# Region masks inside the pick products, x loaded channel-first, bf16 maxima

## The chip, the cores and the metric

The kernel runs on all 8 cores of one Trainium2 chip. Each core takes 4 of the 32 images, as two pairs of images (pair 0 and pair 1, written `.0` and `.1` behind the name of a phase), and no core speaks to another. The metric is the device time of the slowest core, in microseconds, and the median of several runs is given. A core has these engines: PE (TensorE: matrix products; PEld is its weight load), DVE (VectorE), ACT (ScalarE), POOL (GpSimd) and SP (SyncE, which here only issues DMAs). Each works through its own list in order and waits on semaphores.

## The reference, cut to what matters

```python
x = x + local(group_norm(x))            # 8x8 windows, shifted by 4
t = tokens(x)
t = t + causal(layer_norm(t))           # full causal attention, 256 tokens an image
t = t + experts(layer_norm(t))          # 8 experts, the best two by softmax gates

def local(x):                           # 16 heads of 16 channels
    q, k, v = windows(roll(x)) @ Wq.T, ... @ Wk.T, ... @ Wv.T + bv
    logits = unit(q) @ unit(k).T * exp(min(logit_scale, log 100)) + 16 * sigmoid(bias)
    logits = where(region_of_query != region_of_key, -inf, logits)
    return roll_back(softmax(logits) @ v @ Wo.T + bo)
```

Group normalization takes mean and variance over all tokens of an image and 8 neighbouring channels. Rolling the image by 4 leaves some windows with tokens from opposite edges. Such tokens lie in up to four regions of a window, and a token attends only to tokens of its own region. The softmax does not change when one number is subtracted from all logits of a row, so the number only has to be near the largest one.

## The kernel before, in words

A pair of images is 512 tokens, handled as four tiles of 128 tokens (two windows each), and 256 channels, as two halves of 128. The lists `ORDER` (line 84) fix for every engine the sequence of phases; a phase is a name such as `Ws2` and a pair. `run` in each engine's block says what a phase does. The products write into three PSUM buffers `pb` of 1,024 columns in turn (`BUF`), and into two small ones, `p6` and `p7`. A precise product is made of three: high by high, high by low and low by high (`high_low`, line 1005), for which the weights `w_raw` are split into `w_h` (ACT, line 445) and `w_l` (DVE, line 661).

The phases which matter here:

- G1 turns x (tokens on partitions) so that channels are on partitions: eight PE transposes for each pair (line 1051). ACT copies the result to `gn_c` (lines 480 and 483) and DVE takes statistics of it (line 670). G2a and G2b average them over 8 channels with `avg` on PE (line 1137) and form the scale, ACT taking the inverse root (lines 450, 452) and writing the normalized x (line 490). G3x splits it (DVE, lines 800 and 802), G3a to G3d project it to q, k and v.
- P1, P2 and P3 are the splits of the weight chunks: ACT rounds, DVE subtracts. A chunk is a column range of one half of the input channels.
- T1 and T2 begin the table of position biases.
- M0 to M3 form rough local scores in bf16, of which DVE takes the maximum of each row and head into `cm` (line 947). Mr turns `cm` on PE with an identity (line 1297) into `p6`, ACT writes it negated to `c_neg` (line 575). LM1r and LM2r do so with the causal maxima `lm` (line 1260).
- Ws0 to Ws3 (one for each tile) form the precise local scores: four products of 512 columns put the region mask into all four banks (`reg_k`, `reg_q`, line 1312), 16 "picks" subtract the maxima (line 1319: a constant 0/1 matrix over 16 rows of `c_neg`), then 48 small products add q by k (line 1328). ACT takes the exponential (line 612). Wv multiplies with v, Wt and WOt turn and WOp projects.
- L1n to LOp are the causal attention (S and V its scores and values), E1n to X7 the experts.
- `FILL` (line 126) lists phases before which PE makes spare products of 512 columns (`keep_warm`, line 1024), which nobody reads.

SP's loads are on one queue in this order: x of pair 0, two weight chunks, x of pair 1, eight constants, the other chunks (lines 368 to 375). ACT's queue has the identity and `avg` (lines 433, 434), POOL's five small loads.

Of the kernel before, what the change touches and what calls it, by code (L numbers as in the profile page):

```python
# [70 lines left out]
def places(tp):  # L71
# [3 lines left out]
    for w, wr, wc, rows, cols, r0, c0 in pieces(tp):  # L75
# [10 lines left out]
        G1.0 G2a.0 G2b.0 G1.1 T1.0 G3a.0 G2a.1 T2.0 G2b.1 G3b.0 G3c.0 G3d.0 G3a.1 G3b.1 T3.0 T4.0 T6.0 G4q.0 G4k.0 G3c.1  # L86
        G3d.1 M0.0 M1.0 M2.0 M3.0 Mr.0 Ws0.0 G4q.1 G4k.1 Ws1.0 M0.1 Wv0.0 M1.1 M2.1 Ws2.0 Wv1.0 Ws3.0 M3.1 Wt0.0 Mr.1
        Wt1.0 Wv2.0 Wv3.0 Wt2.0 Wt3.0 WOt.0 Ws0.1 WOp.0 Ws1.1 Wv0.1 Ws2.1 L1t.0 Wt0.1 Wv1.1 Ws3.1 L2.0 Wt1.1 Wv2.1
        LM1a.0 LM1b.0 Wv3.1 Wt2.1 Wt3.1 LM1c.0 WOt.1 LM2a.0 LM1r.0 S10.0 LM2b.0 V10.0 S11.0 LM2c.0 WOp.1 S12.0 V11.0
        S13.0 V12.0 LM2r.0 V13.0 S20.0 LT1.0 S21.0 V20.0 S22.0 V21.0 L1t.1 S23.0 V22.0 V23.0 L2.1 LT2.0 LM1a.1 LM1b.1  # L90
# [5 lines left out]
        G1.0 P1.0 G2b.0 G1.1 G3a.0 G2b.1 T2.0 G3b.0 G3c.0 G3d.0 T2x.0 G3n.0 G3a.1 G3b.1 G4q.0 G4k.0 G3c.1 G3d.1 G4o.0
        Mr.0 G3n.1 Ws0.0 G4q.1 G4k.1 Ws1.0 G4o.1 Wv0.0 Ws2.0 Ws3.0 Wv1.0 Mr.1 Wv2.0 Wv3.0 P2.0 WOt.0 Ws0.1 Ws1.1 L1n.0
        Wv0.1 Ws2.1 L1t.0 Wv1.1 Ws3.1 L2.0 Wv2.1 Wv3.1 WOt.1 LM1r.0 S10.0 S11.0 S12.0 Q1a.0 S13.0 L1n.1 LM2r.0 Q1b.0
        S20.0 S21.0 S22.0 L1t.1 S23.0 Q2a.0 P3.0 Q2b.0 L2.1 LM1r.1 LOt.0 S10.1 S11.1 LM2r.1 S12.1 E1n.0 S13.1 Q1a.1
# [3 lines left out]
        G1.0 G2a.0 G2b.0 P1.0 G3x.0 G1.1 T1.0 G2a.1 G2b.1 T0.0 G3x.1 G3a.0 T2.0 G3b.0 G3c.0 G3d.0 G3s.0 G3n.0 T3.0 T4.0
        T5.0 G3a.1 G3b.1 G4b.0 G4l.0 G4q.0 G3c.1 G3d.1 M0.0 M1.0 M2.0 M3.0 G3s.1 G3n.1 Ws0.0 G4b.1 G4q.1 G4l.1 M0.1 M1.1
        M2.1 Ws1.0 Ws2.0 M3.1 Ws3.0 Wt0.0 Wt1.0 Wt2.0 Wt3.0 WOt.0 Ws0.1 P2.0 WOp.0 L1n.0 Ws1.1 L1t.0 Ws2.1 Wt0.1 Wt1.1
        L2.0 Ws3.1 LM1a.0 LM1b.0 Wt2.1 Wt3.1 LM1c.0 WOt.1 LM2a.0 LM2b.0 LM2c.0 WOp.1 L1n.1 LT1y.0 L1t.1 L2.1 LT2y.0
# [1391 lines left out]
```

## Time and profile before

| what | value |
|---|---|
| median of 3 runs | 291.78 us (289.97, 291.78, 304.92) |
| the profiled execution's own time | 289.4 us |
| its span, core 1 | 287.6 us (cores 281.9 to 287.6) |
| PE busy | 243.7 us (85%), 3,250 products |
| DVE busy | 183.2 us (64%) |
| ACT busy | 120.7 us (42%) |
| granted TensorE clock, core 1, mean | 0.964 |

Busy time is not the limit by itself: an engine that waits for nobody can be idle. What sets the end is read from the chain of waits, which goes back from the last instruction to whatever released it. The granted clock is a share of full speed; in a stretch where it is 0.50, PE runs at 1.2 GHz, and at 1.00 at 2.4 GHz. 7.93 of the 8.56 MB move on SP's and ACT's queues, most of it in the first 27 us.

### The profile page before, as it was taken

The numbers are of one execution on the slowest core, as the hardware profiler recorded it, in microseconds if no ns is written. First come the engines' busy times: TensorE is split into PE (matmuls) and PEld (weight loads), VectorE is DVE, ScalarE is ACT, GpSimd is POOL, SyncE is SP. The second block draws the span as 40 slices with busy tenths as digits, with TensorE's granted clock in tenths as the row PEclk, the third lists the DMA queues.
The fourth block names the chain that finished last, engine by engine and source line by source line (L and its number), as shares of the span: only waits on it lengthen the run. The fifth ranks groups of instructions, "written<-read, shape, count | busy, mean of one in ns | idle before, by whom it ended". The sixth has DMA issues, their size and how long they took to land.

```text
span 287.6 us, 7433 instructions; the slowest of 8 cores (281.9 to 287.6 us)
## 1 busy us (share of the span) xinstructions
PE 243.7 (85%) x3250; PEld 180.1 (63%) x3250; DVE 183.2 (64%) x408; ACT 120.7 (42%) x232; POOL 4.8 (2%) x14
## 2 busy tenths in 40 slices
PE   0479989889876996978989989878989999799995
PEld 0357876466654764856548668534756778568684
DVE  2385889597451498068847412599841597878975
ACT  1455839277345545560343788403466410110000
POOL 4000000000000000000000002000000000000000
PEclk9999999779978899995999999999999999999999
DMA  6896004000000000000000000000000000000101
GB/s 114 239 249 233 2 0 149 2 2 2 5 2 2 0 6 2 2 0 2 2 0 3 2 2 2 0 0 2 2 3 2 0 2 18 21 18 0 36 22 36
DMA packets 5840, 8.56 MB, mean 30 GB/s; under 512 B 1844, under 2 KB 4784, under 8 KB 5552
## 3 DMA queue, kind: packets, MB, share of 16 engines
q1 hardware_dynamic: 5360, 7.93, 9.8%
q8 instruction: 26, 0.43, 0.6%
q10 hardware_dynamic: 288, 0.13, 0.3%
q0 software_dynamic: 160, 0.02, 0.1%
q14 instruction: 6, 0.05, 0.1%
HBM read 7.03 MB, written 1.05 MB: 28 GB/s over the span
## 4 chain that ended last, share of the span: by engine, by line
PE 57%; DVE 25%; ACT 8%; DMA 4%; issue 4%; SPq 0%; DVEq 0%; ACTq 0%
PE p L1012 23%; DVE lm L941 5%; DMA w_raw<-in_w_all 4%; DVE res L722 4%; PE p L1388 3%; PE p L1051 3%; PE p L1030 3%; PE p L1406 3%; PE p L1377 3%; PE p L1328 2%; ACT split_buf L594 2%; DVE cm L947 2%; ACT ring L612 2%; PE p L1312 2%; PE p L1247 2%
## 5 line engine op out<-in xcount | busy, mean ns | idle before, releaser
L722 DVE SCALAR_TENSOR_TENSOR res<-p,gates,res 128x256 f32<-128x256 f32 x64 | 30.8, 483 | 6.7 <-PE p L1012 4.1
L594 ACT ACTIVATE split_buf<-p 128x768 f32<-128x768 f32 x32 | 24.2, 810 | 22.0 <-PE p L1388 20.5
L941 DVE TENSOR_REDUCE lm<-p 128x4 f32<-128x1024 f32 (+1 forms) x24 | 28.0, 1219 | 6.5 <-PE p L1247 6.3
L1012 PE MATMUL p<-w_h 128*128 128x512 f32 x64 | 25.8, 404 | 1.5 <-DVE res L722 1.5
L1012 PE MATMUL p<-w_h,s_h 128*128 128x256 f32 (+1 forms) x80 | 25.3, 317 | 1.8 <-issue 1.8
L612 ACT ACTIVATE ring<-p 64x512 f32<-64x512 f32 x32 | 19.0, 593 | 18.7 <-PE p L1328 18.3
L1012 PE MATMUL p<-w_h,w_l 128*128 128x512 f32 x64 | 25.0, 391 | 0.0
L1012 PE MATMUL p<-w_l,w_h 128*128 128x512 f32 x64 | 24.9, 390 | 0.0
L1012 PE MATMUL p<-w_l,s_h 128*128 128x256 f32 (+1 forms) x80 | 24.8, 310 | 0.0
L1012 PE MATMUL p<-w_h,s_l 128*128 128x256 f32 (+1 forms) x80 | 24.7, 309 | 0.0
L1012 PEld LDWEIGHTS p<-w_h,s_h 128*128 128x128 f32 x80 | 15.6, 194 | 3.6 <-issue 2.3
L1012 PEld LDWEIGHTS p<-w_l,s_h 128*128 128x128 f32 x80 | 15.6, 195 | 0.9
L1012 PEld LDWEIGHTS p<-w_h,s_l 128*128 128x128 f32 x80 | 15.5, 194 | 0.7
L1237 PE MATMUL p<-causal_q,identb 128*128 128x256 bf16 (+1 forms) x48 | 11.3, 334 | 5.5 <-DVE lm L941 2.9
L1012 PEld LDWEIGHTS p<-w_h 128*128 128x128 f32 x64 | 12.0, 188 | 4.8 <-DVE res L722 2.3
L1406 PE MATMUL p<-split_buf,lv 128*17 128x256 f32 (+1 forms) x256 | 13.1, 328 | 1.3 <-ACT split_buf L594 1.3
L1051 PE MATMUL p<-ident,qkf 128*128 128x128 f32 x64 | 9.7, 301 | 5.3 <-DVE qkf L702 3.5
L982 DVE TENSOR_TENSOR ring<-ring,ebias 128x512 f32<-128x512 f32 x16 | 10.6, 687 | 5.1 <-ACT ring L612 5.1
L1012 PEld LDWEIGHTS p<-w_h,w_l 128*128 128x128 f32 x64 | 12.0, 188 | 2.7
L1012 PEld LDWEIGHTS p<-w_l,w_h 128*128 128x128 f32 x64 | 12.0, 188 | 2.2
L947 DVE TENSOR_REDUCE cm<-p 128x8 f32<-128x512 f32 x16 | 10.0, 685 | 3.8 <-PE p L1285 3.8
L989 DVE RECIPROCAL rw<-p 128x16 f32<-128x16 f32 x8 | 2.0, 255 | 15.8 <-PE p L1358 15.8
(241 smaller groups left out, 507.1 us busy)
## 6 DMA issues: line engine op xcount, KB each, us to landing
w_raw<-in_w_all SPq DMA_DIRECT2D x4, 512.0 KB, 9.5
w_raw<-in_w_all SPq DMA_DIRECT2D x2, 1024.0 KB, 11.9
res<-in_x_nat SPq DMA_DIRECT2D x2, 512.0 KB, 4.1
out<-res SPq DMA_DIRECT2D x8, 128.0 KB, 1.7
oT<-in_x_win SPq DMA_DIRECT2D x1, 512.0 KB, 6.2
ring<-in_x_win SPq DMA_DIRECT2D x1, 512.0 KB, 12.7
pick<-in_c_pick SPq DMA_DIRECT2D x1, 128.0 KB, 4.9
ident<-in_c_ident ACTq DMA_DIRECT2D x1, 64.0 KB, 6.4
```

The source lines that it names most:

```text
L594: act.activation(ring_l[:, 2 * (m % 2) + s], pb[b][:].rearrange("p (h c) -> p h c", h=2)[:, :, 0:384], ACT.Exp).then_inc(free[b], 1)
L612: o = act.activation(ring[own, t % 2, 512 * s:512 * s + 512].rearrange("p (n q) -> p n q", q=NW), pb[b][own, :].rearrange("p (n c) -> p n ...
L722: v.scalar_tensor_tensor(res[i][:, t, :], pb[b][:, D * k:D * k + D], gates[i][:, 4, t, e:e + 1], res[i][:, t, :], ALU.mult, ALU.add).then_ ...
L941: v.tensor_reduce(dst, src, AX.X, ALU.max).then_inc(free[b], 1)
L947: v.tensor_reduce(cm[i][:, t, 8 * s:8 * s + 8].rearrange("p (j h) -> p j h", j=2), pb[b][:].rearrange("p (j c) -> p j c", j=2)[:, :, 0:256 ...
L982: v.tensor_tensor(pr, pr, ebias[:, 8 * s:8 * s + 8], ALU.mult).then_inc(S["c_prob"], 1)
L1012: o = pe.matmul(dst, lhs[a](k), rhs[b](k), start=first and n == 0, stop=n == len(terms) - 1, skip_group_check=not first)
L1030: pe.matmul(pb[b][:, 0:512], identb[:], causal_q[:].unsqueeze(1).to_broadcast([P, 4, P]), start=True, stop=True)
L1051: o = pe.transpose(pb[b][:, 512 * ct + P * t:512 * ct + P * t + P], src[:, t, P * ct:P * ct + P], ident[:])
L1237: pe.matmul(bank[-1].rearrange("p (h k) -> p h k", k=keys)[:, :, keys - P:keys], identb[:], causal_q[:].unsqueeze(1).to_broadcast([P, per, ...
L1377: pe.matmul(diagonals, identb[:], causal_k[:].unsqueeze(1).to_broadcast([P, 2, P]), start=True, stop=False, skip_group_check=True)
L1406: o = pe.matmul(dst, lv[i][:, 2 * blk + k0, head(m // 2, m % 2, j), :], ring_l[:, 2 * (m % 2) + j // 2, j % 2, c0:c1], start=k0 == 0, stop ...
```

## The change

**x.** The host lays x out with channels on partitions, and it is loaded straight into `gn_c`. Pair 0 comes in two halves: one as the first load of SP's queue, one as the second of ACT's, behind `avg`. The G1 work of PE and ACT is gone. PE's first wait is now for `identb` (the bf16 identity), loaded third on ACT's queue; `ident` is fourth.

**Weight chunks.** The first chunks have 768 columns instead of 1,024, and a new chunk pair holds columns 768 to 1,023 (the output projection of the local attention). P2 is now the split of that pair, early: behind G2b.0 on ACT and behind G3x.0 on DVE. The old P2 and P3 are P3 and P4.

**Masks.** `cm` has 20 columns a tile and is bf16. The last four are loaded: 32,768 where a token is not in region r. They are turned and negated together with the maxima, so that rows 16 to 19 of `c_neg` hold the mask of the queries. The constant `pick_k` has the keys' regions in these rows. The four mask products in each Ws are gone, and the picks contract over 20 rows.

**bf16 maxima.** `cm` and `lm` are bf16, and are turned with `identb`.

**Fill.** Ten spare products stand before G3a.0; all spare products now use `identb` alone.

```diff
-FILL = {("LM1b", 1): 8, ("LM1c", 1): 4, ("LM2a", 0): 12, ("M0", 1): 4, ("M1", 0): 2, ("S10", 0): 2, ("Ws0", 1): 6}
+FILL = {("G3a", 0): 10, ("LM1b", 1): 8, ("LM1c", 1): 4, ("LM2a", 0): 12, ("M0", 1): 4, ("M1", 0): 2, ("S10", 0): 2, ("Ws0", 1): 6}
...
-        cm = [sb(f"cm{p}", [P, NT, HEADS]) for p in range(PAIRS)]
-        lm = [sb(f"lm{p}", [P, NT, HEADS]) for p in range(PAIRS)]
+        cm = [sb(f"cm{p}", [P, NT, HEADS + REGIONS], BF16) for p in range(PAIRS)]
+        lm = [sb(f"lm{p}", [P, NT, HEADS], BF16) for p in range(PAIRS)]
...
-        W_CHUNKS = [(k, c) for c in ((0, 1024), (1024, 2048), (2048, 4096)) for k in range(CT)]
+        W_CHUNKS = [(k, c) for c in ((0, W_CO), (W_CO, W_LQK), (W_LQK, W_EXP), (W_EXP, W_ALL)) for k in range(CT)]
...
-            sp.dma_start(xw[0], x_win[0]).then_inc(DMA["xwin_loaded"][0], 16)
+            sp.dma_start(gn_c[0][:, 1], x_chan[0, 1]).then_inc(DMA["xchan_loaded"][0], 16)
...
-                    for dst, src in ((bv_c[:], bv), (bo_b[BIAS:P], bo.partition_broadcast(P - BIAS)), (odd_rows[:], c_odd), (reg_q[:], c_reg_q),
-                                     (reg_k[:], c_reg_k), (pick[:], c_pick), (two_q[:], c_two_q), (two_k[:], c_two_k)):
+                    for dst, src in ((bv_c[:], bv), (bo_b[BIAS:P], bo.partition_broadcast(P - BIAS)), (odd_rows[:], c_odd), (cm[0][:, :, HEADS:], c_reg),
+                                     (cm[1][:, :, HEADS:], c_reg), (pick_k[:], c_pick_k), (two_q[:], c_two_q), (two_k[:], c_two_k)):
...
+            act.dma_start(avg[:], c_avg).then_inc(avg_loaded, 16)
+            act.dma_start(gn_c[0][:, 0], x_chan[0, 0]).then_inc(DMA["xchan_loaded"][0], 16)
+            act.dma_start(identb[:], c_identb).then_inc(identb_loaded, 16)
             act.dma_start(ident[:], c_ident).then_inc(ident_loaded, 16)
-            act.dma_start(avg[:], c_avg).then_inc(avg_loaded, 16)
...
-                if phase == "G1":
-
-                    b, c = BUF["G1", i, 0]
-                    wait(act, full[b], c + 1)
-                    act.activation(gn_c[i][:, 0], pc[b][:, 0], ACT.Copy).then_inc(S["gn_raw"], 1)
-
-                    wait(act, S["v_step"], at("v_step", "G1", i, 2))
-                    act.activation(gn_c[i][:, 1], pc[b][:, 1], ACT.Copy).then_inc(S["gn_raw"], 1)
...
-                            o = pe.matmul(p6[32 * r:32 * r + HEADS, P * t:P * t + P], cm[i][:, t, :], ident[:],
+                            o = pe.matmul(p6[32 * r:32 * r + HEADS + REGIONS, P * t:P * t + P], cm[i][:, t, :], identb[:],
...
-                    a = P * (t % 2)
-                    for j in range(4):
-                        pe.matmul(bank[j], reg_k[:, a:a + P], reg_q[:, a:a + P].unsqueeze(1).to_broadcast([P, 4, P]),
-                                  start=True, stop=False, skip_group_check=True)
...
-                            rows = slice(32 * j, 32 * j + HEADS)
-                            pe.matmul(bank[j][:, P * m:P * m + P], pick[rows, m, :], c_neg[i][rows, P * t:P * t + P],
-                                      start=False, stop=False, skip_group_check=True)
+                            rows = slice(32 * j, 32 * j + HEADS + REGIONS)
+                            pe.matmul(bank[j][:, P * m:P * m + P], pick_k[rows, t % 2, m, :], c_neg[i][rows, P * t:P * t + P],
+                                      start=m == 0, stop=False, skip_group_check=True)
```

The beginning of PE's list before: G1.0, G2a.0, G2b.0, G1.1, T1.0, and the first projection of G3a.0.

```order
L1003 UNCONDITIONAL_BRANCH
L1051 MATMUL p<-ident,oT 128x128 x8
L1137 MATMUL p<-mg,avg 128x4
L1137 MATMUL p<-sm,avg 128x4
L1051 MATMUL p<-ident,ring 128x128 x8
L1087 MATMUL p<-res,qkf 128x225
L1012 MATMUL p<-w_h,s_h 128x512
```

The same place now:

```order
L987 UNCONDITIONAL_BRANCH
L1117 MATMUL p<-mg,avg 128x4
L1117 MATMUL p<-sm,avg 128x4
L1070 MATMUL p<-res,qkf 128x225
L1012 MATMUL p<-identb 128x512 x10
L996 MATMUL p<-w_h,s_h 128x512
L996 MATMUL p<-w_l,s_h 128x512
```

Both groups of eight transposes are gone, and ten spare products stand between T1 (`res<-p` of the table) and G3a.0.

DVE's list before, from the end of G2b.0: P1.0 (`w_l`), G3x.0, G1.1 and T1.0.

```order
L794 SCALAR_TENSOR_TENSOR sm<-sm 128x4
L661 TENSOR_TENSOR w_l<-w_raw,w_h 128x1024 x2
L800 CAST s_h<-ow 128x2x256
L802 TENSOR_TENSOR s_l<-ow,s_h 128x2x256
L800 CAST s_h<-ow 128x2x256
L802 TENSOR_TENSOR s_l<-ow,s_h 128x2x256
L670 BN_STATS st<-p 128x6 x4
L674 MEMSET carrier 128x1
L678 BN_AGGR mg<-st 128x2 x4
L739 TENSOR_SCALAR scale_b<-scale_b 128x16
```

And now, where the second `w_l` row is the new P2.0:

```order
L778 SCALAR_TENSOR_TENSOR sm<-sm 128x4
L652 TENSOR_TENSOR w_l<-w_raw,w_h 128x768 x2
L784 CAST s_h<-ow 128x2x256
L786 TENSOR_TENSOR s_l<-ow,s_h 128x2x256
L784 CAST s_h<-ow 128x2x256
L786 TENSOR_TENSOR s_l<-ow,s_h 128x2x256
L652 TENSOR_TENSOR w_l<-w_raw,w_h 128x256 x2
L659 BN_STATS st<-ring 128x6 x4
L661 MEMSET carrier 128x1
L663 BN_AGGR mg<-st 128x2 x4
L724 TENSOR_SCALAR scale_b<-scale_b 128x16
```

P1.0 has 768 columns, and P2.0 with 256 columns stands ahead of the statistics of pair 1.

PE's list before, from Mr.0 into Ws0.0, and its first score products (rows with `ak_h`, `aq_h`):

```order
L1297 MATMUL p<-ident,cm 16x128 x16
L1312 MATMUL p<-reg_q,reg_k 128x512 x4
L1319 MATMUL p<-neg,pick 128x128 x16
L1328 MATMUL p<-aq_h,ak_h 128x128 x4
L1328 MATMUL p<-aq_l,ak_h 128x128 x4
L1328 MATMUL p<-aq_h,ak_l 128x128 x4
```

And now:

```order
L1278 MATMUL p<-identb,cm 20x128 x16
L1296 MATMUL p<-neg,pick_k 128x128 x16
L1305 MATMUL p<-aq_h,ak_h 128x128 x4
L1305 MATMUL p<-aq_l,ak_h 128x128 x4
L1305 MATMUL p<-aq_h,ak_l 128x128 x4
```

The four products of 512 columns between the turned maxima and the picks are gone; the turn writes 20 rows instead of 16 for each quarter.

## Rows read from the trace of the kernel before

**Rows 1.** Chain of waits in order of time: start us, us, engine, tile, line.

```profile
19.59 4.02 PE p L1012 x12
...
54.30 1.94 PE p L1297 x32
...
56.27 0.60 ACT neg L575
...
59.01 1.24 DVE qkf L825
...
63.60 1.25 PE p L1312 x4
...
65.18 1.34 PE p L1328 x46
...
71.96 1.02 PE p L1312 x4
...
199.98 0.78 PE p L1260 x24
```

**Rows 2.** Stretches: from:to, length, PE busy (instructions), granted clock, DMA share, GB/s.

```profile
54.00:55.00 1.00, 0.70 (x16) 0.50 0.00 0
...
61.00:62.00 1.00, 1.00 (x7) 0.50 0.00 0
...
64.00:65.00 1.00, 1.00 (x24) 0.88 0.00 0
...
68.00:81.00 13.00, 10.96 (x390) 1.00 0.02 4
...
79.00:82.00 3.00, 1.64 (x39) 0.89 0.00 0
```

**Rows 3.** Timeline of the start: start us, us, engine, line, operation, [idle before <-releaser].

```profile
9.17 1.43 DVE L670 BATCH_NORM_STATS2 st<-p 128x6 f32<-128x256 f32 x4 [6.26 <-PE p L1051]
...
10.80 0.28 DVE L678 BATCH_NORM_AGGREGATE mg<-st 128x2 f32<-128x6 f32 x3
...
11.95 1.06 ACT L445 ACTIVATE w_h<-w_raw 128x1024 fp32r<-128x1024 f32 x1 [1.39 <-DMA w_raw<-in_w_all]
...
12.31 2.12 SPq L375 DMA_DIRECT2D w_raw<-in_w_all  x4
...
12.33 0.59 PE L1137 MATMUL p<-mg,avg 128*128 128x4 f32 x2 [3.20 <-DMA avg<-in_c_avg]
...
16.07 2.35 DVE L661 TENSOR_TENSOR w_l<-w_raw,w_h 128x1024 fp32r<-128x1024 f32 x2
...
16.73 1.11 PE L1087 MATMUL p<-res,qkf 2*128 2x225 f32 x2
...
20.47 1.42 DVE L670 BATCH_NORM_STATS2 st<-p 128x6 f32<-128x256 f32 x4
...
23.77 0.16 DVE L781 COPY sm<-p 128x4 f32<-128x4 f32 x1 [0.98 <-PE p L1137]
```

**Rows 4.** DMA issues: queue, count, KB each, median us to landing.

```profile
oT<-in_x_win SPq DMA_DIRECT2D x1, 512.0 KB, 6.2
...
avg<-in_c_avg ACTq DMA_DIRECT2D x1, 64.0 KB, 11.1
```

**Rows 5.** The third weight chunk's load alone, issued at 12.31.

```profile
DMA to landing us min/median/max: 6.0/6.0/6.0
```

**Rows 6.** Part 3 of the page: queues, packets, MB, share of 16 engines.

```profile
q1 hardware_dynamic: 5360, 7.93, 9.8%
...
q0 software_dynamic: 160, 0.02, 0.1%
```

**Rows 7.** Timeline of PE: two groups like the one at 19.59, their first products.

```profile
31.36 0.39 PE L1012 MATMUL p<-w_h,s_h 128*128 128x512 f32 x1
...
33.42 0.39 PE L1012 MATMUL p<-w_h,s_h 128*128 128x512 f32 x1
```

**Rows 8.** Groups by line, all of PE's picks: xcount, busy us and mean ns, idle before.

```profile
L1319 PE MATMUL p<-neg,pick 16*128 16x128 bf16 x128 | 3.2, 217 | 0.0
```

More of the change, by code:

```diff
@@ L85 @@
 "tensor": """
[L86 to L90, printed above, removed]
@@ L91 @@
-        LM1c.1 LM2a.1 LM2b.1 LM1r.1 LM2c.1 LOt.0 S10.1 LM2r.1 S11.1 LOp.0 V10.1 S12.1 V11.1 S13.1 V12.1 E1a.0 V13.1
-        S20.1 LT1.1 S21.1 E1b.0 S22.1 V20.1 V21.1 E1c.0 S23.1 X0.0 E2t.0 V22.1 V23.1 E2s.0 LT2.1 X1.0 LOt.1 X2.0 LOp.1
-        X3.0 X4.0 E1a.1 X5.0 E1b.1 X6.0 E1c.1 X0.1 X7.0 E2t.1 X1.1 E2s.1 X2.1 X3.1 X4.1 X5.1 X6.1 X7.1
+        G2a.0 G2b.0 T1.0 G3a.0 G2a.1 T2.0 G2b.1 G3b.0 G3c.0 G3d.0 G3a.1 G3b.1 T3.0 T4.0 T6.0 G4q.0 G4k.0 G3c.1 G3d.1
+        M0.0 M1.0 M2.0 M3.0 Mr.0 Ws0.0 G4q.1 G4k.1 Ws1.0 M0.1 Wv0.0 M1.1 M2.1 Ws2.0 Wv1.0 Ws3.0 M3.1 Wt0.0 Mr.1 Wt1.0
@@ new lines @@
+        Wv2.0 Wv3.0 Wt2.0 Wt3.0 WOt.0 Ws0.1 WOp.0 Ws1.1 Wv0.1 Ws2.1 L1t.0 Wt0.1 Wv1.1 Ws3.1 L2.0 Wt1.1 Wv2.1 LM1a.0
+        LM1b.0 Wv3.1 Wt2.1 Wt3.1 LM1c.0 WOt.1 LM2a.0 LM1r.0 S10.0 LM2b.0 V10.0 S11.0 LM2c.0 WOp.1 S12.0 V11.0 S13.0
+        V12.0 LM2r.0 V13.0 S20.0 LT1.0 S21.0 V20.0 S22.0 V21.0 L1t.1 S23.0 V22.0 V23.0 L2.1 LT2.0 LM1a.1 LM1b.1 LM1c.1
+        LM2a.1 LM2b.1 LM1r.1 LM2c.1 LOt.0 S10.1 LM2r.1 S11.1 LOp.0 V10.1 S12.1 V11.1 S13.1 V12.1 E1a.0 V13.1 S20.1 LT1.1
+        S21.1 E1b.0 S22.1 V20.1 V21.1 E1c.0 S23.1 X0.0 E2t.0 V22.1 V23.1 E2s.0 LT2.1 X1.0 LOt.1 X2.0 LOp.1 X3.0 X4.0
@@ L94 @@
+        E1a.1 X5.0 E1b.1 X6.0 E1c.1 X0.1 X7.0 E2t.1 X1.1 E2s.1 X2.1 X3.1 X4.1 X5.1 X6.1 X7.1
     """,
     "scalar": """
[L96 to L99, printed above, removed]
@@ L100 @@
-        E1a.0 Q1b.1 S20.1 S21.1 E1b.0 S22.1 E1c.0 Q2a.1 S23.1 E2t.0 Q2b.1 LOt.1 E1n.1 E1a.1 E1b.1 E1c.1 E2t.1
+        P1.0 G2b.0 P2.0 G3a.0 G2b.1 T2.0 G3b.0 G3c.0 G3d.0 T2x.0 G3n.0 G3a.1 G3b.1 G4q.0 G4k.0 G3c.1 G3d.1 G4o.0 Mr.0
+        G3n.1 Ws0.0 G4q.1 G4k.1 Ws1.0 G4o.1 Wv0.0 Ws2.0 Ws3.0 Wv1.0 Mr.1 Wv2.0 Wv3.0 P3.0 WOt.0 Ws0.1 Ws1.1 L1n.0 Wv0.1
+        Ws2.1 L1t.0 Wv1.1 Ws3.1 L2.0 Wv2.1 Wv3.1 WOt.1 LM1r.0 S10.0 S11.0 S12.0 Q1a.0 S13.0 L1n.1 LM2r.0 Q1b.0 S20.0
+        S21.0 S22.0 L1t.1 S23.0 Q2a.0 P4.0 Q2b.0 L2.1 LM1r.1 LOt.0 S10.1 S11.1 LM2r.1 S12.1 E1n.0 S13.1 Q1a.1 E1a.0
@@ L101 @@
+        Q1b.1 S20.1 S21.1 E1b.0 S22.1 E1c.0 Q2a.1 S23.1 E2t.0 Q2b.1 LOt.1 E1n.1 E1a.1 E1b.1 E1c.1 E2t.1
     """,
     "vector": """
[L103 to L106, printed above, removed]
@@ L107 @@
-        LM1a.1 LM1b.1 LM1c.1 LM2a.1 LM2b.1 LM2c.1 LOt.0 P3.0 LOp.0 E1n.0 E1a.0 LT1y.1 E1c.0 E2l.0 E2y.0 LT2y.1 X0.0 X1.0
-        LOt.1 X2.0 LOp.1 E1n.1 X3.0 X4.0 E1a.1 X5.0 X6.0 E1c.1 X0.1 E2l.1 X7.0 E2y.1 X1.1 X2.1 X3.1 X4.1 X5.1 X6.1 X7.1
+        G1.0 G2a.0 G2b.0 P1.0 G3x.0 P2.0 G1.1 T1.0 G2a.1 G2b.1 T0.0 G3x.1 G3a.0 T2.0 G3b.0 G3c.0 G3d.0 G3s.0 G3n.0 T3.0
+        T4.0 T5.0 G3a.1 G3b.1 G4b.0 G4l.0 G4q.0 G3c.1 G3d.1 M0.0 M1.0 M2.0 M3.0 G3s.1 G3n.1 Ws0.0 G4b.1 G4q.1 G4l.1 M0.1
+        M1.1 M2.1 Ws1.0 Ws2.0 M3.1 Ws3.0 Wt0.0 Wt1.0 Wt2.0 Wt3.0 WOt.0 Ws0.1 P3.0 WOp.0 L1n.0 Ws1.1 L1t.0 Ws2.1 Wt0.1
@@ L773, in run @@
                 if phase == "G1":
-                    b, c = BUF["G1", i, 0]
-                    wait(v, full[b], c + 1)
-                    stats("G1", i, 0, [pc[b][:, n // 2, 256 * (n % 2):256 * (n % 2) + 256] for n in range(4)], mgs[i])
+                    v.wait_ge(DMA["xchan_loaded"][i], 32 if i == 0 else 16)
+                    stats("G1", i, 0, [gn_c[i][:, n // 2, 256 * (n % 2):256 * (n % 2) + 256] for n in range(4)], mgs[i])
                 if phase == "G2a":
@@ L1097, in run @@
                     b, c = BUF["T3", 0, 0]
+                    pe.wait_ge(ident_loaded, 16)
                     pe.wait_ge(prep_a, 2)
@@ L1382, in run @@
                         rows = slice(32 * j, 32 * j + HEADS)
-                        pe.matmul(bank[j], pick[rows, m, :], neg[i][rows, blk, :], start=False, stop=False, skip_group_check=True)
+                        pe.matmul(bank[j], pick_k[rows, 0, m, :], neg[i][rows, blk, :], start=False, stop=False, skip_group_check=True)
                     for kp, qp in ((0, 0), (0, 1), (1, 0)):
@@ L1463 @@
     same = (region[None, :] == np.arange(REGIONS)[:, None]).astype(np.float32)
-    keys, queries = np.zeros((4, 32, 2 * P), np.float32), np.zeros((4, 32, 2 * P), np.float32)
-    keys[:, 0:REGIONS], queries[:, 0:REGIONS] = same, np.where(same, 0.0, -32768.0)
+    barred = np.where(same, 0.0, 32768.0).astype(np.float32).reshape(REGIONS, 2, P).transpose(2, 1, 0)
+    pick_k = np.zeros((4, 32, 2, 4, P), np.float32)
+    pick_k[:] = pick.reshape(4, 32, 1, 4, P)
+    pick_k[:, HEADS:HEADS + REGIONS] = same.reshape(REGIONS, 2, 1, P)
+    pick_k[:, HEADS + REGIONS:] = 0.0
     two_k, two_q = np.zeros((P, 2, NW), np.float32), np.zeros((P, 2, 2, NW), np.float32)
```

81 lines of the change are left out of this document (36 added, 45 removed).

## The prediction

> **What bounds the kernel now.** I read the chain of waits first, then the clock in windows, then the timeline of the first 27 us. No single engine is the limit: in [rows 1] work passes from PE to ACT, to DVE and back, so an edit counts only where its instruction is on that chain. The reader should look there at what stands where the change reaches. Before 24 us there is one group of twelve projections that takes 4.02 us. At 54.30 the 32 records that turn the maxima take 1.94 us, ACT's negated copy follows at 56.27, and DVE scales the second pair's queries and keys at 59.01. The four region products take 1.25 us at 63.60 and 1.02 us at 71.96. Then the clock [rows 2]: the granted share is 0.50 from 54 to 55 us and again from 61 to 62, it rises within 64 to 65 (mean 0.88), is 1.00 from 68 to 81, and falls within 79 to 82 (mean 0.89), where PE is busy for 1.64 of 3 us. So the local-attention stretch sits close to a fall of the clock.
>
> **The start.** Before, x comes with tokens on partitions, PE turns it, and DVE's statistics start at 9.17. They take 1.43 us and the merging ends about 11.1, yet the group mean on PE starts only at 12.33, after 3.20 us of waiting for `avg` [rows 3]. `avg` was the second load on ACT's queue, needed 11.1 us, and so landed beside SP's second load, whose split starts at 11.95 [rows 3, 4]. Thus the transposes (two groups of eight) were not what ended last for pair 0; removing them and ACT's four copies is worth nothing by itself. Now `avg` goes first, but half of x takes its old place as ACT's second load. Bytes ahead and beside it: 64+256+256+384 = 960 KB, against 576 KB when x landed before (0.7 + 6.2 = 6.9) and 1,152 KB at 12.3. Interpolated, x is complete at 10.4. With 1.43 us of statistics and 0.3 of merging the mean starts at 12.1, a gain of 0.2. If queues did not share, x would land at 6.9, and the weight split on ACT, ahead of the inverse root there, would hold the gain to about 1.2; if ACT's queue were served worse than before, a loss of 1. I take 0.2, as the row of `avg` is the nearest.
>
> DVE then does the same total (the splits of 768 and 256 columns equal the 2.35 us of 1,024), but the new P2 stands between G3x.0 and the statistics of pair 1, and waits for weight chunk 3, queued on SP behind the constants. Chunk 2 before: issued 12.31, landed 6.0 later [rows 3, 5], at 18.3. Ahead of it 256 KB go (about 1.0 us), it is a quarter of its size (1.5), and chunk 3 adds 0.5: 16.3. But the two mask loads into `cm` are 1,024 pieces of 8 bytes, 64 for each engine. The software queue's packets average 29 ns (0.1% of 16 engines' 287.6 us over 160) and SP's average 84 ns (9.8% over 5,360) [rows 6], so 1.9 to 5.4 us: landing at 18.2 to 21.7. DVE arrives at P2 about 19.4, so the stall is 0 to 2.3; I take 0.5, nearer the end of the small packets.
>
> **The Trainium skill**, DMA: Bandwidth & Descriptors, section Specifications, says that transfers under 512 B become a read-modify-write. That speaks against these pieces, and no row here times one alone. If each cost twice 29 ns, chunk 3 would land at 20.0 and the sum would be 0.1 us later; at several times that it is rival 3.
>
> On PE, ten fill products of 512 columns now run between T1 and G3a.0. Twelve products with 4,608 columns took 4.02 us at 19.59, and the like group takes 2.06 us (31.36 to 33.42) [rows 1, 7]: 0.87 ns a column at 1.2 GHz against 0.45 at 2.4. The fill's 5,120 columns take 4.5 us at the slow level. T1 (1.11 us) starts near 14, so the fill ends near 19.5, the time at which G3a.0 started. If the clock rises meanwhile, G3a.0 ends at 21.6 instead of 23.6. The next step then waits for pair 1's statistics (DVE, 20.47 to about 22.4), so of those 2 us only the 0.98 us that DVE waited at 23.77 can be had [rows 3]; I take 0.8. If the clock does not rise, 0. Start: 0.2 - 0.5 + 0.8 = **0.5 us gained** (ends: 2.0 gained, 3.3 lost).
>
> **Turning the maxima.** Mr is 16 fp32 products, recorded as 32, and takes 1.94 us at 54.30, at the slow level; Mr.1 has another such row. With bf16 it is 16 products. The nearest price is the 16-row pick, bf16 over 128 columns: 3.2 us for 128, 25 ns each [rows 8]. That makes 0.4 us, or 0.8 if slow. Each Mr saves 1.1 to 1.5 us, and both are on the chain (the first because ACT's copy and inverse root, and DVE's scaling at 59.01, follow it): **2.4 us** for two. The four LM turns take 0.78 us each, as at 199.98 [rows 1], and become 12 x 25 ns = 0.3: **1.9 us**. Ends: nothing for a turn beside DVE's reductions, which DVE then decides, up to 4.9 in all six.
>
> **Region products.** Eight groups of four 512-column products go; the same mask comes in on four more contraction rows of the picks, whose count and columns stay, so they cost nothing more. On the chain are the group at 63.60 (1.25) and four like the one at 71.96 (1.02, 1.02, 0.86, 1.02). The group of Ws0.0 was cover for ACT's 0.60 us copy, which now stands bare, but that phase ends before DVE's scaling at 59.01 lets the next one start: nothing. Those of Ws1.1 and Ws2.1 lie beside DVE and ACT. **5.1 us**; below, 2.0, if DVE's reductions take the wait over between 63 and 80; above, 6.5.
>
> **What it costs.** The removed products were the densest PE work between 56 and 114 us, and the rise between 64 and 65 us came with a group of them [rows 1, 2]. A Ws phase at 1.2 GHz costs its products at 65.18 (1.34 us) and part of its picks again: 1.6 us. I charge two such phases more than now (Ws1.0, whose rise at 64 came with the group, and one of Ws2.0 and Ws3.0), **3.2 us**; from 0 to five phases, 8.0.
>
> The Trainium skill, TensorE: Matmul & The Clock Gate, Part 1, says that the low clock is the default and that activity releases it. The rows agree: a fall where PE idles for 1.36 of 3 us, a rise where it is busy. By it the removal of work can cost more than the work's time.
>
> **Sum.** 0.5 + 2.4 + 1.9 + 5.1 - 3.2 = 6.7 us off the profiled execution's 289.4: **282.7 us**. That execution is 0.8% under the median 291.78; the other undisturbed-looking run is 289.97. Everything after 200 us is moved as a whole.
>
> **Rivals.**
> (1) *The clock holds.* Mask products were not what kept it up; transposes and projections do. For it: from 68 to 81 us the clock is 1.00, though only two such groups stand there. Then the 3.2 us are not paid: 279.5; with the start at its best 278.0.
> (2) *The clock takes it back.* Ws1.0, Ws2.0, Ws3.0, Ws0.1 and Ws3.1 all run at 1.2 GHz: 289.4 - 9.9 + 8.0 = 287.5. For it: PE is idle for nearly half of 79 to 82 us, and the clock fell there. Against: six fill products remain before Ws0.1.
> (3) *Slower: the mask pieces stall the start.* ACT's P2 stands ahead of G3a.0's copies, and DVE's ahead of pair 1's statistics, so each us that chunk 3 lands after 19.4 moves all that follows. At 200 ns a piece it lands at 29.1: stall 9.7 instead of 0.5, which gives 282.7 + 9.2 = 291.9. It decides from about 160 ns a piece (landing 26.5). Against: the mean of 84 ns includes packets of kilobytes.
> (4) *The gain does not arrive*, because DVE's reductions and ACT's exponentials take over most waits: only the start and the two Mr turns count, 2.9 us: 286.5.
>
> **How the numbers follow.** Forecast 0.45 (280.5 to 285), rival 1 0.20, rival 2 0.18, rival 3 0.05, rival 4 0.12. Two per cent, about what a measurement of this kernel can tell from no change, is 5.8 us: 285.9 from the median. Faster: nearly all of the forecast, rival 1, and a little of 2 and 4: 0.63. Slower by over 2% needs rival 3 at a piece price past 200 ns or more falls of the clock than I can place: 0.05. The rest, 0.32, is within. The range 277.0 to 288.5 leaves out rival 3 and the tails of 1 and 2.
>
> **What would show it.** The statistics of pair 0 start at 10 to 11 us, and the group mean about 12. DVE's split of the 256-column chunk shows whether it waited for ACT. G3a.0's twelve products take near 2.1 us, not 4.0. Each Mr takes 0.4 to 0.8 us and each LM turn 0.3. No 512-column product stands in a Ws phase but the fills. Wrong would be: a granted clock of 0.50 through Ws2.0 and Ws3.0 (rival 2), a split that waits beyond 22 us (rival 3), or Ws phases that end no earlier against DVE's reductions (rival 4).

## The result and the profile after

The changed kernel takes **295.74 us** (median of 4 runs, 292.84 to 300.22). Against the kernel before, run beside it, the ratio is **1.0132, 95% interval 1.0071 to 1.0193**: 1.3% slower, where 282.7 us and 3% faster were forecast, and above the range's upper end of 288.5. (Ratios here compare undisturbed runs alone, two of the changed kernel's four, so they are not the quotients of the medians, and the profiled executions of d1 and d4 below were disturbed ones, whose lost clock may be on the high side.) The profiled execution took 295.35 us, its span on core 5 is 293.6.

Spans and mean granted TensorE clock, of the least and the most delayed core and of the two dies:

```profile
core 4: 286.0 us, clock 0.916
core 5: 293.6 us, clock 0.895
...
die 0 (median of its cores): 288.9 us, clock 0.911
die 1 (median of its cores): 291.4 us, clock 0.901
```

Before, the clock was 0.950 to 0.987 on the eight cores. Now it is 0.889 to 0.921 on all of them: the kernel does something on every core that lowers it.

Stretches of PE on core 5 (from:to, length, PE busy with instructions, granted clock, DMA share, GB/s), which answer to [rows 2]:

```profile
54.00:55.00 1.00, 0.33 (x16) 1.00 0.00 0
57.00:58.00 1.00, 0.00 (x0) 0.50 0.00 0
60.00:65.00 5.00, 5.00 (x75) 0.50 0.01 3
65.00:67.00 2.00, 2.00 (x13) 0.50 0.00 0
68.00:81.00 13.00, 12.63 (x346) 0.50 0.02 4
70.00:80.00 10.00, 9.63 (x248) 0.50 0.02 5
...
81.00:87.00 6.00, 5.30 (x114) 0.50 0.00 0
...
88.00:97.00 9.00, 6.08 (x150) 1.00 0.01 2
97.00:101.00 4.00, 3.78 (x17) 0.57 0.00 0
108.00:122.00 14.00, 12.13 (x153) 0.52 0.01 2
198.00:210.00 12.00, 11.88 (x109) 0.50 0.00 1
```

From 68 to 81 us the clock was 1.00 before and is 0.50 now. PE looks busier (12.63 of 13 us instead of 10.96) because each product lasts longer. Three more falls follow, the last at 196 to 210 us, where no edits stand but the shorter LM turn and the operand of the spare products.

The chain of waits (start us, us, what) says what that costs, beside [rows 1]:

```profile
58.49 1.94 PE p L1034 x8
...
62.68 2.56 PE p L1305 x36
65.24 1.82 PE p L1012 x4
...
73.99 2.57 PE p L1305 x41
78.60 2.57 PE p L1305 x41
...
98.14 4.16 PE p L996 x24
...
116.90 10.73 PE p L996 x48
...
174.33 8.63 PE p L996 x48
```

The products of a Ws phase (L1305, line 1328 before; a row holds only the part of the 48 that is on the chain) take 2.56 us instead of 1.34, in Ws2.0 and Ws3.0 (73.99, 78.60) too, where the prediction's text had set its mark for rival 2. (So it is on cores 3, 5 and 6; on four others both run at the full clock.) WOp's 24 projections (98.14) and the 48 of the causal attention (116.90) are in part slow as well; the like group of 48 at 174.33, at the full clock, takes 8.63 us instead of 10.73.

The start on core 5, which answers to [rows 3] (timeline: start us, us, engine, line, operation, [idle before <-releaser]):

```profile
10.92 1.41 DVE L659 BATCH_NORM_STATS2 st<-ow 128x6 f32<-128x256 f32 x4 [8.00 <-DMA ow<-in_x_chan]
...
12.89 0.56 PE L1117 MATMUL p<-mg,avg 128*128 128x4 f32 x2 [12.89 <-DVE mg L663]
...
16.00 3.83 PE L1012 MATMUL p<-identb 128*128 128x512 bf16 x10
...
19.63 0.47 PE L996 MATMUL p<-w_h,s_h 128*128 128x512 f32 x1
...
20.47 0.76 DVE L652 TENSOR_TENSOR w_l<-w_raw,w_h 128x256 fp32r<-128x256 f32 x2
...
23.44 0.16 DVE L765 COPY sm<-p 128x4 f32<-128x4 f32 x1
```

The load issues that answer to [rows 4] (what, queue, count, KB each, us to landing):

```profile
ow<-in_x_chan ACTq DMA_DIRECT2D x1, 256.0 KB, 9.7
...
w_raw<-in_w_all SPq DMA_DIRECT2D x2, 128.0 KB, 5.3
avg<-in_c_avg ACTq DMA_DIRECT2D x1, 64.0 KB, 4.2
...
cm<-in_c_reg SPq DMA_DIRECT2D x2, 4.0 KB, 6.1
```

x's half on ACT's queue lands 9.7 us behind its issue and starts the statistics at 10.92. The mask pieces land in 6.1 us and the split of the small chunk (20.47) starts without idle time: rival 3's stall is not there.

**Where the time went, stretch by stretch.** Three marks are found in every core's PE timeline: the first product of Mr.0, of LM1r.0 and of LM1r.1. Means over the eight cores of one profiled execution each, with the least and the largest:

| stretch (us) | before | after | forecast gain | measured gain |
|---|---|---|---|---|
| start to Mr.0 | 52.80 (51.08-54.55) | 52.98 (52.16-53.91) | 0.5 | -0.2 |
| Mr.0 to LM1r.0 | 86.95 (82.54-90.50) | 87.36 (84.06-90.32) | 2.4 + 5.1 - 3.2 = 4.3 | -0.4 |
| LM1r.0 to LM1r.1 | 52.04 (51.92-52.35) | 51.93 (51.86-51.97) | 0.95 (two turns) | 0.1 |
| LM1r.1 to the start of PE's last product | 90.13 (89.90-90.57) | 94.02 (93.92-94.15) | 0.95 (two turns) | -3.9 |

The last stretch is the plainest: eight cores within 0.7 us of each other before, within 0.3 after, and 3.9 us apart.

The low clock is counted in clock-us: each us by its missing share of clock, 1 us at 0.50 being half a one. In the second stretch the cores lost 3.4 to 13.7 clock-us before (mean 8.1) and 15.4 to 25.4 after (mean 20.2). A line through the eight cores gives 0.58 us of time for a clock-us before and 0.64 after, and a length of 82.3 us at no loss before, 74.4 after. (The second is an extrapolation: no core of after lost under 15.4.) By these lines the removed work was worth 7.9 us in that stretch (standard error 1.9 us, an estimate from the scatter of the cores about their lines), and the 12.1 more clock-us cost it all again.

### The profile page after: what moved, and what is told of

Its sections match the earlier page's. It is cut to its first block, busy times and chain, and to the rows that moved or that the text cites. A ratio compares the mean times of both kernels' runs of the same rounds, so it can differ in the third digit from the quotient of the medians.

```text
span 293.6 us, 7192 instructions; the slowest of 8 cores (286.0 to 293.6 us)
## 1 busy us (share of the span) xinstructions
PE 246.7 (84%) x3132; PEld 184.7 (63%) x3132; DVE 183.4 (62%) x410; ACT 118.2 (40%) x230; POOL 4.8 (2%) x14
## 4 chain that ended last, share of the span: by engine, by line
PE 60%; DVE 24%; ACT 8%; issue 3%; DMA 3%; ACTq 0%; DVEq 0%
PE p L996 25%; DVE lm L925 6%; PE p L1305 4%; PE p L1365 4%; PE p L1012 3%; DVE res L707 3%; DMA ow<-in_x_chan 3%; PE p L1034 3%; PE p L1383 3%; PE p L1354 3%; ACT split_buf L585 2%; ACT ring L603 2%; PE p L1228 2%; PE p L1360 2%; PE p L1218 1%
## 5 line engine op out<-in xcount | busy, mean ns | idle before, releaser
L585 ACT ACTIVATE split_buf<-p 128x768 f32<-128x768 f32 x32 | 24.2, 809 | 25.4 <-PE p L1365 23.9
L925 DVE TENSOR_REDUCE lm<-p 128x4 bf16<-128x1024 f32 (+1 forms) x24 | 28.0, 1218 | 6.0 <-PE p L1228 5.9
L996 PE MATMUL p<-w_h,s_h 128*128 128x256 f32 (+1 forms) x80 | 26.1, 327 | 0.0
L996 PE MATMUL p<-w_l,s_h 128*128 128x256 f32 (+1 forms) x80 | 25.5, 319 | 0.0
L996 PE MATMUL p<-w_h,s_l 128*128 128x256 f32 (+1 forms) x80 | 25.4, 318 | 0.0
L996 PEld LDWEIGHTS p<-w_h,s_h 128*128 128x128 f32 x80 | 16.5, 207 | 1.3 <-issue 0.3
L996 PEld LDWEIGHTS p<-w_l,s_h 128*128 128x128 f32 x80 | 16.6, 207 | 0.9
L996 PEld LDWEIGHTS p<-w_h,s_l 128*128 128x128 f32 x80 | 16.5, 206 | 0.7
L1218 PE MATMUL p<-causal_q,identb 128*128 128x256 bf16 (+1 forms) x48 | 10.8, 317 | 6.7 <-DVE lm L925 3.8
L1034 PE MATMUL p<-ident,qkf 128*128 128x128 f32 x64 | 10.4, 314 | 6.3 <-DVE qkf L687 3.8
L931 DVE TENSOR_REDUCE cm<-p 128x8 bf16<-128x512 f32 x16 | 10.4, 686 | 7.4 <-PE p L1266 7.4
L1012 PE MATMUL p<-identb 128*128 128x512 bf16 x48 | 14.1, 439 | 0.3 <-DVE lm L925 0.3
L1034 PEld LDWEIGHTS p<-ident,qkf 128*128 128x128 f32 x64 | 8.3, 161 | 7.9 <-issue 7.8
```

What stands on the lines that cost most here:

```text
L585: act.activation(ring_l[:, 2 * (m % 2) + s], pb[b][:].rearrange("p (h c) -> p h c", h=2)[:, :, 0:384], ACT.Exp).then_inc(free[b], 1)
L925: v.tensor_reduce(dst, src, AX.X, ALU.max).then_inc(free[b], 1)
L931: v.tensor_reduce(cm[i][:, t, 8 * s:8 * s + 8].rearrange("p (j h) -> p j h", j=2), pb[b][:].rearrange("p (j c) -> p j c", j=2)[:, :, 0:256 ...
L996: o = pe.matmul(dst, lhs[a](k), rhs[b](k), start=first and n == 0, stop=n == len(terms) - 1, skip_group_check=not first)
L1012: pe.matmul(pb[b][:, 0:512], identb[:], identb[:].unsqueeze(1).to_broadcast([P, 4, P]), start=True, stop=True)
L1034: o = pe.transpose(pb[b][:, 512 * ct + P * t:512 * ct + P * t + P], src[:, t, P * ct:P * ct + P], ident[:])
```

## The experiments

Theory A: the region products' time on PE kept the clock up in the local attention. Theory B: it was the fill's operand, since all spare products now stream the identity. Theory C: the fp32 turns of the maxima had kept it up elsewhere. "Lost" is the mean over the cores of the profiled execution, in clock-us, from 50 to 128 us and from 190 to 270 us.

| kernel | ratio to before, 95% | lost 50-128 | lost 190-270 |
|---|---|---|---|
| before | 1 | 7.1 | 0.1 |
| after | 1.0132 (1.0071-1.0193) | 20.1 | 6.8 |
| a1_causal_fill | 1.0168 (1.0102-1.0234) | 16.5 | 3.9 |
| b1_ident_fill | 0.9995 (0.9963-1.0027) | 6.5 | 0.9 |
| a2_old_masks | 1.0007 (0.9980-1.0035) | 6.8 | 4.4 |
| a3_spare_ident | 1.0004 (0.9977-1.0030) | 7.7 | 4.2 |
| c1_lm_fp32 | 1.0020 (0.9994-1.0045) | 19.0 | 0.2 |
| c2_spare_lm_fp32 | 0.9892 (0.9846-0.9938) | 8.6 | 0.0 |
| c4_spare_lm_thrice | 0.9894 (0.9853-0.9935) | 5.5 | 0.0 |
| c3_x_only | 0.9934 (0.9885-0.9984) | 6.0 | 0.6 |
| d2_x_no_fill | 0.9956 (0.9927-0.9986) | 5.1 | 0.9 |
| d1_more_fills | 0.9819 (0.9776-0.9863) | 5.7 | 0.5 |
| d3_two_spares | 0.9911 (0.9884-0.9939) | 10.1 | 0.8 |
| d4_two_more_fills | 0.9970 (0.9935-1.0005) | 12.4 | 1.7 |

### The fill's operand: a1 and b1

In the changed kernel, all fills but G3a's stream the causal mask again; in the kernel before, the fills stream the identity:

```diff
-    pe.matmul(pb[b][:, 0:512], identb[:], identb[:]...)       # a1, from after
+    pe.matmul(pb[b][:, 0:512], identb[:], (identb if phase == "G3a" else causal_q)[:]...)
-    pe.matmul(pb[b][:, 0:512], identb[:], causal_q[:]...)     # b1, from before
+    pe.matmul(pb[b][:, 0:512], identb[:], identb[:]...)
```

> The changed kernel, but every spare product except the ten ahead of G3a.0 streams the causal mask again, as before, instead of the identity. Count, columns and places of the spare products stay. Theory A (the region products that are gone had kept the clock up): nothing comes back; mean granted clock stays near 0.90, the low stretches at 52-88, 103-121 and 190-210 us stay, time 293 to 296. Theory B (what the spare products stream had kept the clock up): the low stretch at 190-210, where only the operand of spare products differs from before, is gone on most cores, clock 0.93 or more, time 284 to 290. Theory C (the fp32 turns of the maxima had kept it up): as theory A.

> The kernel before with one edit: its spare products stream the identity instead of the causal mask. Theory A and theory C: no change, 289 to 292, clock 0.96 to 0.98. Theory B: slower, 292 to 297, with a new low stretch near 190 to 205 us and longer ones between 80 and 96 us; clock 0.95 or less.

a1 is as slow as after (1.0168) and b1 as fast as before (0.9995). Theory B falls. (a1's profiled execution, 291.69 us, is the quickest of its four; its median is 295.03. In it the late fall of about 14 us is on four of the eight cores, which is why its loss past 190 us is lower than after's; a2 and a3 below, with the identity as operand, show it on four and on three.)

### The region products, and products of no use in their place: a2 and a3

a2 has the four region products and the 16-row picks again. a3 keeps the change and puts four spare products where the region products stood:

```diff
+    for j in range(4):
+        pe.matmul(bank[j], identb[:], identb[:].unsqueeze(1).to_broadcast([P, 4, P]), start=True, stop=True)
```

> The changed kernel with the old masks: four products of 512 columns in each Ws phase put the region mask in, picks contract over 16 rows, cm has 16 columns; x by channels, bf16 maxima and the identity as fill operand stay. Theory A: the clock between 50 and 128 us is back near 0.90 (now 0.70 and 0.80), time 286 to 290, although 7 us of PE work come back. Theory B: clock between 50 and 128 us improves little, the low stretch at 190-210 stays at 14 us, time 294 to 299. Theory C: clock unchanged, time about 298 to 300.

> The changed kernel with four more spare products of 512 columns in each Ws phase, at the place of the old region products: identity by identity, nobody reads them. PE time is that of the old masks. Theory A in its plain form (any busy PE time at that place will do): clock between 50 and 128 us near 0.90, time 286 to 290. Theory B (what is streamed counts; an identity has one value other than zero in a row): the clock stays near 0.75 there and the added work is paid, 298 to 304.

Both give about 289.4 us, and the loss from 50 to 128 us is back at 7 to 8 clock-us. a3's products compute nothing, add PE time, and make the kernel 1.3% faster than the change. So it is PE's work at that place, not the mask, that held the clock, and Theory A stands. The late fall stays in part. On three of a3's cores it comes 1.1 to 1.2 us behind the start of LM1r.1 and lasts about 14 us, as on all eight of after (there 0.6 to 1.0 us behind it). On the other five a fall of about 7 us comes 1.0 to 1.4 us ahead of that turn, so that turn cannot have caused it. Core 4 is one of the three (stretches as above):

```profile
50.00:90.00 40.00, 32.96 (x852) 0.91 0.01 3
90.00:128.00 38.00, 31.27 (x550) 0.91 0.01 2
190.00:204.00 14.00, 13.13 (x114) 0.52 0.01 1
```

### The turns of the causal maxima: c1, c2 and c4

c1 is the changed kernel with `lm` and its turn in fp32, c2 is a3 with the same, c4 is a3 with each bf16 turn issued three times:

```diff
-        lm = [sb(f"lm{p}", [P, NT, HEADS], BF16) for p in range(PAIRS)]       # c1, c2
+        lm = [sb(f"lm{p}", [P, NT, HEADS]) for p in range(PAIRS)]
-    o = pe.matmul(p6[...], lm[i][:, t, :], identb[:], ...)
+    o = pe.matmul(p6[...], lm[i][:, t, :], ident[:], ...)
-                        for r in range(4):                                   # c4
+                        for r in range(12):
+                            r %= 4
```

> The changed kernel with one part undone: the four turns of the long-row maxima (LM1r, LM2r) are fp32 again, 24 records and 0.8 us each instead of 0.34. In the changed kernel every core's clock falls to 0.50 about 1 us behind the first turn of pair 1 and stays there for 7 to 14 us between 189 and 211. Theory C (the turn's own PE time kept the clock up there): that spell is gone or under 4 us on most cores, the spells between 50 and 125 us stay as in the changed kernel, and the time falls by 3 to 5 us, to about 291 to 292. Theory A alone (only the region products matter, and the late spell has another cause, such as the fill's operand or the phase at which work arrives): the late spell stays at 7 to 14 us and the time at 295, or 0.5 to 1 above.

> a3_spare_ident (four spare identity products of 512 columns in each Ws phase) with the four turns of the long-row maxima in fp32 again. Theory C together with A: both causes of low clock are undone, the late spell of 4 to 14 us that a3 still shows is gone, mean granted clock 0.96 to 0.98, time 285 to 287, 1 to 1.5% under the kernel before. If the late spell has another cause: 289.5 as in a3, with the spell still there.

> a3_spare_ident with each bf16 turn of the long-row maxima issued three times over (36 products, about 0.9 us, as long as the fp32 turn). If it is the length of PE's work there that keeps the clock up: no late spell and a time of 285 to 287, as c2. If it is the fp32 kind: the spell stays and the time is 289.5 to 290.

PE's timeline around the first LM turn of pair 1, in the changed kernel (core 5):

```profile
195.95 0.34 PE L1241 MATMUL p<-identb,lm 128*16 128x128 bf16 x12
196.32 0.40 PE L1218 MATMUL p<-causal_q,identb 128*128 128x256 bf16 x2
197.45 0.61 PE L1218 MATMUL p<-causal_q,identb 128*128 128x256 bf16 x2 [0.73 <-DVE lm L925]
...
198.72 1.97 PE L1034 MATMUL p<-ident,ow 128*128 128x128 f32 x8
```

and with the fp32 turn alone put back (c1, core 2):

```profile
195.31 0.85 PE L1241 MATMUL p<-ident,lm 128*16 128x128 f32 x24
196.09 0.39 PE L1218 MATMUL p<-causal_q,identb 128*128 128x256 bf16 x2
196.81 0.39 PE L1218 MATMUL p<-causal_q,identb 128*128 128x256 bf16 x2 [0.33 <-DVE lm L925]
...
197.94 1.09 PE L1034 MATMUL p<-ident,ow 128*128 128x128 f32 x8 [0.30 <-DVE lm L925]
```

The reader should see two things. The turn is 0.51 us shorter, but the second L1218 row behind it waits for DVE's reduction in both: it starts 1.50 us after the turn's start either way, the idle time in front of it grows from 0.33 to 0.73 us, and nothing is gained. And only in the first the clock falls, so that the same eight products of L1034 take 1.97 us instead of 1.09. The wider idle time is not what came before the fall (core 5; from:to, length, PE busy, granted clock):

```profile
196.00:196.50 0.50, 0.48 (x18) 1.00 0.00 0
196.60:196.70 0.10, 0.10 (x2) 0.50 0.00 0
```

The clock is down by 196.60, while PE still works, and the idle time starts at 196.72; on five of the eight cores the fall comes ahead of that idle time. In the 4 us up to the turn PE is busy for 2.48 us in both kernels, and no idle time in the 10 us ahead of the fall is longer than 0.99 us on any core. What differs ahead of it is the turn's own work. In c1 the last stretch of the table above is 90.14 us (94.02 in after), while the falls from 50 to 128 us stay; Theory C holds for this place. c2 undoes both causes at once, and the ratios add up, as far as intervals of half a per cent and more can tell: 1.0132, less 0.0112 (c1) and 0.0128 (a3), is 0.9892, which is what c2 gives. c4 gives the same with bf16 products (0.9894; last stretch 90.04), so here it is not the fp32 kind that matters: more of PE's work in the turns is enough. (These kernels change all four LM turns at once, so the falls ahead of LM1r.1, which are gone from c4 and from all but one core of c2, are not put down to one of them.)

### What the loads are worth: c3 and d2

c3 is the change with only its loads, identity fill and the ten products ahead of G3a.0; d2 has not even those ten:

```diff
-FILL = {("G3a", 0): 10, ("LM1b", 1): 8, ...}
+FILL = {("LM1b", 1): 8, ...}
```

> The change with only its loads kept: x with channels on partitions, the four weight chunks, the identity fill and its ten products ahead of G3a.0; region products, 16-row picks and fp32 turns are those of the kernel before. If the loads are worth what pair 1's statistics copy showed (0.33 us earlier): 288.9 against 289.2, same by any verdict, and a clock of 0.95 to 0.98 with no spell past 185 us on most cores. If the loads themselves bring part of the late spell: the spell shows here and the time is 290 to 292.

> c3_x_only without the ten spare products ahead of G3a.0: of the change only the loads of x with channels on partitions and the four weight chunks are left. If c3's 0.7% came from the loads, 288 to 288.5 here as well, with the first projections as early as in c3. If the ten products brought it (a higher clock for the twelve projections of G3a.0, 2.05 us instead of 4.02), G3a.0 takes 3 to 4 us here and the time is 289.5 to 290.5.

In d2, the twelve products of G3a.0 run from 18.01 to 22.2 us (the first and the last, core 0), in after on core 5 from 19.63 to 21.9. Over the eight cores they take 4.1 us in before and in d2, and 2.6 in after and in c3. The stretches print a granted clock of 1.00 here, where the trace has no clock record yet, so the level is read from the products' length, 0.77 us for the first here and 0.47 in after:

```profile
18.01 0.77 PE L998 MATMUL p<-w_h,s_h 128*128 128x512 f32 x1 [3.37 <-DVE s_l L788]
...
21.78 0.41 PE L998 MATMUL p<-w_h,s_l 128*128 128x256 f32 x1
```

So the ten products shorten G3a.0 as intended, as at a higher clock, but the two ratios (0.9934 and 0.9956) lie within each other's intervals: what they bring is not told apart from nothing. The loads are worth about 0.4%. Where is not settled: Mr.0 starts no earlier (means 52.80 before, 52.80 in c3, 53.49 in d2), and the second stretch is shorter in these executions (85.84 and 84.58 us against 86.95) at a little less lost clock.

### More spare products, or fewer: d1, d3 and d4

d1 is c4 with eleven more spare products ahead of the falls that were left; d3 is c4 with two spare products in each Ws instead of four; d4 is both:

```diff
-FILL = {("G3a", 0): 10, ...
+FILL = {("G4q", 1): 4, ("LM1a", 0): 2, ("LM1c", 0): 3, ("Wt0", 0): 2, ("G3a", 0): 10, ...     # d1, d4
-                    for j in range(4):
+                    for j in range(2):                                                      # d3, d4
```

> c4_spare_lm_thrice (1.1% under the kernel before) with eleven more spare identity products, put where that kernel's clock still falls: four ahead of the channel turns of pair 1 (G4q.1, PE idle for 1.5 us there and the clock falls at 57 to 62), two ahead of Wt0.0 (fall at 78 to 83), two ahead of LM1a.0 and three ahead of LM1c.0 (fall at 122 to 130). If PE's idle times ahead of these falls cause them, most cores lose less than 3 clock-us between 50 and 130 instead of 5 to 6, and the time is 284 to 286.5 beside c4's 288. If spare products cost more than the clock gives back, or each fall only moves to the next idle time: 288 to 289, with falls at other places.

> c4_spare_lm_thrice with two spare products in each Ws phase instead of four. If the clock only needs some dense work there, the low spells stay as in c4 and sixteen products of 0.26 us are saved, of which about half stand on the chain: 286 to 287. If two are too little: spells of 8 to 20 us between 55 and 122 come back on some cores and the time is 289 to 292.

> d1_more_fills with two spare products in each Ws phase instead of four. If both ideas hold, the least time of all: 283 to 285.5. If two are too little, as in d3: 287 to 291, with long spells between 60 and 122 us.

d1 is 1.8% faster than the kernel before (0.9819, from three runs), and faster than c4 (0.9894) by little more than the intervals allow: they just overlap. On the cores where no fall is left before 185 us, the second stretch takes 80.5 us (cores 0 and 3). Core 3, stretches as above:

```profile
50.00:90.00 40.00, 32.69 (x888) 1.00 0.01 3
90.00:128.00 38.00, 31.61 (x609) 1.00 0.01 2
196.00:211.00 15.00, 13.75 (x228) 1.00 0.01 3
```

d3 loses more clock (10.1) and is no slower than c4: its second stretch is 82.83 us beside 82.96, so what the clock took, the sixteen products that are left out seem to have given back. At the same loss of 6.8 clock-us, d3's core 0 takes 81.1 us in that stretch, four of c4's cores 82.8 to 82.9. d4 was expected to be the fastest and is not told from before (0.9970). Why the eleven products help beside four spares and not beside two is not settled.

## Why the prediction was wrong

**The step that failed is the charge in "What it costs".** Its mechanism was right: PE's densest work goes, and the clock falls. Its size was not: two Ws phases at the slow level, 3.2 us. Measured, the second stretch lost 12.1 more clock-us, about 7.3 us at 0.6 us each, and the last stretch took 3.9 us more. The charge counted only the products of Ws phases, and their number was not far off: by the granted clock over each phase's products, 0.2 of a core's eight Ws phases were slow before and 3.0 after (means of the eight cores; four on core 5: Ws1.0, Ws2.0, Ws3.0, Ws3.1). At the prediction's 1.6 us each, 2.8 more make 4.5 us, and the rest lies outside them. For a fall takes all that PE does until the clock comes back, on core 5 31 us without a break: channel turns (L1034, 1.94 us at 58.49), fills, M products; in later falls projections (98.14, 116.90). (Cores 3 and 6 have such a long fall too; the other five have shorter ones in the same stretch.)

Rival 2 had the mechanism (0.18) and, with 8.0 us, about the size for the local attention, by luck, as it too counted Ws phases alone, five of them, and it stopped at 114 us. Its doubt, that six fills remain before Ws0.1, held on core 5: the clock was back at 1.00 from 88 to 97 us, and the fills and picks there ran at full speed:

```profile
92.51 1.46 PE L1012 MATMUL p<-identb 128*128 128x512 bf16 x6
93.91 0.40 PE L1296 MATMUL p<-neg,pick_k 20*128 20x128 bf16 x16
```

The four fills at 65.24 (M0.1's) ran at 0.50 and did not end the long fall.

**LM turns: 1.9 us forecast, 0.1 gained and 3.9 lost.** The turn stands beside DVE's reductions, which the text named as the low end ("nothing for a turn beside DVE's reductions"). The saving was taken at full value, and a fall of the clock behind a shorter turn was given no price: the charge stopped at the Ws phases, and the sum moved everything after 200 us as a whole.

**Mr and region products.** Mr.0 takes 0.42 us (53.91), as forecast; the products are gone and the picks (55.12), at 0.40 us for 16, cost the same as in [rows 8]:

```profile
53.91 0.42 PE L1278 MATMUL p<-identb,cm 128*20 128x128 bf16 x16 [1.05 <-DVE cm L931]
55.12 0.40 PE L1296 MATMUL p<-neg,pick_k 20*128 20x128 bf16 x16 [0.79 <-ACT neg L566]
```

The second row's idle time is the wait for ACT's copy that the prediction priced at nothing, rightly: the chain goes from that copy to DVE's scaling (L809, at 57.12) and past this phase. From Mr.0's start to that scaling it is 3.2 us, 4.7 before on core 1, so 1.5 us are saved, as the row said; but the eight cores' means are 3.3 and 4.1, as Mr.0 was not slow on every core, so the term was sized on a slow one. The 7.9 us between the two fitted lines (standard error 1.9) stand against 2.4 + 5.1 = 7.5. d1 keeps four products in each Ws phase, so it can speak for the Mr turns alone: with no fall it takes 80.5 us, against the 82.3 us of before's line. For the region products, d3's core 0 beside c4's (81.1 and 82.8 us at the same lost clock) gives 1.8 us for half of the 32, by this one core. So their removal paid, and rival 4 (DVE and ACT take over the waits) did not happen in full there; that it paid the whole 5.1 us is not shown.

**The start.** x landed 0.5 us later than forecast (statistics at 10.92), the P2 stall was nothing instead of 0.5, and G3a.0 takes 2.1 us on the chain of core 5, as forecast (2.6 in the mean of the cores). But the mean on PE starts at 12.89 on core 5, not 12.1, and over the cores Mr.0 starts 0.2 us later. The step compared one core with itself: before, Mr.0's start differs between cores by 3.5 us, so a term of 0.5 was below what one core can tell.

**The sum.** Against the forecast of 6.7 us gained stand 4.4 lost (mean of the cores). The difference of 11.1 is 0.7 in the start, 4.7 in the second stretch (4.3 forecast, -0.4), and 0.8 and 4.8 in the two with LM turns (each rounded).

The Trainium skill, TensorE: Matmul & The Clock Gate, Part 1, says that the low clock is the default and that activity releases it. This case's runs agree that taking PE work away can lower the clock (c1 against after) and giving it useless work can raise it (a3). They differ from a plain reading of it in one respect: from 70 to 80 us PE is recorded busy for 9.63 of 10 us, and the granted clock is 0.50 all along.

## What to carry to other kernels

Before removing PE work, look at the granted clock around it: where it falls and rises near that work, price the removal by all of PE's work up to the next rise (here 0.6 us for each clock-us), not by the phase that lost it. A shorter PE step in front of a wait for another engine can gain nothing and cost several us, as the 0.51 us of the LM turn did. Where work is removed, a few spare products in its place show in one run whether its result or its clock was missed. Here they took the 1.3% back (a3), and with the LM turns repeated and eleven more ahead of other falls the kernel became 1.8% faster than before (d1).
